# Router scores as dot products on VectorE instead of matmul passes on TensorE

## The edit

The score of a token is taken from the tokens themselves: DVE multiplies `x1` less its mean by the router weights, broadcast to all partitions, and sums (SD, one 128x512 instruction a tile); the sums of four tiles are multiplied by `rstd` (SM) and are the column `scol`. SC is now 4 PE transposes of `scol` broadcast, which give 512 columns of `srow`. SCOL and the split router weights are gone. The buffer `acc_sb` is gone too: AC copies the PV sums straight to `ht`, and HE scales them there.

```diff
+    def dot(f, b, i):
+        return [("SD", f, b, i)] + ([("SM", f, b, i // TC)] if i % TC == TC - 1 else [])
...
         for i in range(NT):
             out += [("T", 0, b, i)] + ([("NO", 0, b, i + 2)] if i + 2 < NT else [])
-            out += [("SC", 0, b, i // TC)] if i % TC == TC - 1 else []
-            out += [("WS", 1)] if i == TC else []
+            out += dot(0, b, i) + ([("SC", 0, b, i // TC)] if i % TC == TC - 1 else [])
+            out += [("WS", 0)] if i == TC else []
...
-        out += added(4) + [("NO", 2, b, 0), ("NO", 2, b, 1)] + more(maxima, 6)
-        out += added(5) + turn(0) + added(6) + more(gathered, 1) + turn(1) + added(7) + turn(2)[:1] + more(turned, 1)
+        out += added(4) + [("NO", 2, b, 0), ("NO", 2, b, 1)] + more(maxima, 6) + dot(1, b, 0)
+        out += added(5) + turn(0) + dot(1, b, 1) + added(6) + more(gathered, 1) + turn(1) + dot(1, b, 2)
+        out += added(7) + turn(2)[:1] + dot(1, b, 3) + more(turned, 1)
         out += ([("W2", b + 2, "q", 0)] if b + 2 < B else [])
         out += layer(1, b, 0) + turn(3)[:1] + scales(2, b, 1) + [("NO", 2, b, 4), ("NO", 2, b, 5)]
-        out += layer(1, b, 1) + turn(4) + turn(5) + [("SC", 1, b, 0)] + more(maxima, 7) + turn(6) + turn(7)
-        out += layer(1, b, 2) + [("SC", 1, b, 1)] + more(maxima, 8) + layer(1, b, 3) + [("SCOL", 1, b)] + more(gathered, 0)
+        out += layer(1, b, 1) + turn(4) + turn(5) + [("SC", 1, b, 0)] + dot(1, b, 4) + more(maxima, 7) + turn(6) + turn(7)
+        out += dot(1, b, 5) + dot(1, b, 6) + layer(1, b, 2) + dot(1, b, 7) + more(maxima, 8) + layer(1, b, 3)
+        out += [("SC", 1, b, 1)] + more(gathered, 0)
...
             chunks = groups[3]
-            chunks[0] += [("SC", 0, b + 1, 0)]
-            chunks[2] += [("SC", 0, b + 1, 1)]
-            chunks[4] += [("SCOL", 0, b + 1)]
             for i in range(NT):
-                chunks[5 + i] += [("RT", 0, b + 1, i)]
-            chunks[13] += [("RF", 0, b + 1)] + [("GX", 0, b + 1, i) for i in range(NT)]
+                chunks[i // 2] += dot(0, b + 1, i)
+                chunks[6 + i] += [("RT", 0, b + 1, i)]
+            chunks[3] += [("SC", 0, b + 1, 0)]
+            chunks[5] += [("SC", 0, b + 1, 1)]
+            chunks[14] += [("RF", 0, b + 1)] + [("GX", 0, b + 1, i) for i in range(NT)]
...
+                        eng.dma_start(wr[:], w_router.rearrange("(o e) -> o e", o=1).broadcast_to([P, E])).then_inc(wr_in, 16)
...
                 elif k == "AC":
                     act.wait_ge(pv_done, nth["PV", *e[1:4], LAST_TILE[e[3]]])
-                    if nth[e] > 1:
-                        act.wait_ge(heads_ready, nth[e] - 1)
-                    copy(acc_sb[:], bank(("PV", *e[1:4], 0))).then_inc(ac_ready, 1)
+                    b, g, c = e[1:]
+                    if b:
+                        act.wait_ge(x1_ready, x1_nth["CB", 1, b - 1, NC * g + c])
+                    copy(ht[:, g, c * BANK:(c + 1) * BANK], bank(("PV", *e[1:4], 0))).then_inc(ac_ready, 1)
...
                 elif k == "SC":
                     f, b, c = e[1:]
-                    pe.wait_ge(split, 2)
-                    pe.wait_ge(tl_ready, nth["T", 2 * f, b, TC * (c + 1) - 1])
-                    passes(bank(e), (wr_h, wr_l), nt_of(2 * f, b), NK, lambda w, n: w[:, n:n + 1].broadcast_to([P, P]),
-                           lambda t, n: t[:, TC * c:TC * (c + 1), n, :]).then_inc(sc_done, 1)
-                elif k == "SCOL":
-                    f, b = e[1:]
-                    pe.wait_ge(srow_ready, nth["SC", f, b, 1])
-                    for i in range(NT):
-                        m = eng.matmul(bank(e)[:, i:i + 1], srow[0:1, P * i:P * (i + 1)], ident[0:1, 0:1], start=True, stop=True,
-                                       is_transpose=True)
-                    m.then_inc(scol_done, 1)
+                    pe.wait_ge(scol_ready, nth["SM", f, b, c])
+                    for n in range(TC):
+                        m = eng.transpose(bank(e)[:, n * P:(n + 1) * P], scol[:, TC * c + n:TC * c + n + 1].broadcast_to([P, P]),
+                                          ident[:])
+                    m.then_inc(sc_done, 1)
...
-                elif k == "SCOL":
-                    dve.wait_ge(scol_done, nth[e])
-                    nc.vector.tensor_copy(scol[:], bank(e)[:, 0:NT]).then_inc(scol_ready, 1)
+                elif k == "SD":
+                    f, b, i = e[1:]
+                    dve.wait_ge(wr_in, 16)
+                    settled()
+                    latents = b + 1 if f and b + 1 < B else b if f else b - 1
+                    if latents >= 0:
+                        dve.wait_ge(v_done, nth["V", latents, NT - 1])
+                        dve.wait_ge(k_done, nth["K", latents, NQ - 1, NC - 1])
+                    step(nc.vector.scalar_tensor_tensor(out=junk[:, 0, 0:E], in0=x1[:, i, :], scalar=mv[:, i, 0:1], in1=wr[:],
+                                                        op0=ALU.subtract, op1=ALU.mult, accum_out=dots[:, i:i + 1]))
+                elif k == "SM":
+                    f, b, c = e[1:]
+                    own = slice(TC * c, TC * (c + 1))
+                    dve.wait_ge(rstd_ready, nth["RS", 2 * f, b, c])
+                    settled()
+                    nc.vector.tensor_tensor(scol[:, own], dots[:, own], rstd[:, 2 * f, own], ALU.mult).then_inc(scol_ready, 1)
                 elif k == "RT":
                     f, b, i = e[1:]
-                    dve.wait_ge(scol_ready, nth["SCOL", f, b])
+                    dve.wait_ge(scol_ready, nth["SM", f, b, NC - 1])
                     dve.wait_ge(srow_ready, nth["SC", f, b, NC - 1])
...
-                    nc.vector.tensor_tensor(ht[:, g, c * BANK:(c + 1) * BANK], acc_sb[:], rden[:], ALU.mult
-                                            ).then_inc(heads_ready, 1)
+                    heads = ht[:, g, c * BANK:(c + 1) * BANK]
+                    nc.vector.tensor_tensor(heads, heads, rden[:], ALU.mult).then_inc(heads_ready, 1)
```

More of the change, by code:

```diff
@@ L116, in front @@
             out += scales(0, b, c)
-        out += [("WS", 0), ("NO", 0, b, 0), ("NO", 0, b, 1)]
+        out += [("NO", 0, b, 0), ("NO", 0, b, 1)]
         for i in range(NT):
             out += [("T", 0, b, i)] + ([("NO", 0, b, i + 2)] if i + 2 < NT else [])
-            out += [("SC", 0, b, i // TC)] if i % TC == TC - 1 else []
-            out += [("WS", 1)] if i == TC else []
+            out += dot(0, b, i) + ([("SC", 0, b, i // TC)] if i % TC == TC - 1 else [])
+            out += [("WS", 0)] if i == TC else []
         return out
@@ L130, in project @@
     def project(b, left):
-        out = [] if b else [("F", 0, b, 0), ("F", 0, b, 1), ("SCOL", 0, b)]
+        out = [] if b else [("F", 0, b, 0), ("F", 0, b, 1)]
         out += [("G", 0, b, 0), ("G", 0, b, 1)]
-        out += [] if b else [("WS", 2), ("WS", 3), ("WS", 4)] + [("RT", 0, b, i) for i in range(NT)] + [("RF", 0, b)]
+        out += [] if b else [("WS", 1), ("WS", 2), ("WS", 3)] + [("RT", 0, b, i) for i in range(NT)] + [("RF", 0, b)]
         out += [] if b else [("GX", 0, b, i) for i in range(NT)]
         out += layer(0, b, 2) + layer(0, b, 3) + summed(b, 0) + summed(b, 1)
-        out += layer(0, b, 4) + summed(b, 2) + summed(b, 3) + scales(1, b, 0) + ([] if b else [("WS", 5)])
+        out += layer(0, b, 4) + summed(b, 2) + summed(b, 3) + scales(1, b, 0) + ([] if b else [("WS", 4)])
         out += layer(0, b, 5) + summed(b, 4) + [("NO", 1, b, 0)]
@@ L326, in macaron @@
             own = banks[e] = take("A", 0, 6, 1)
-        elif (k in ("SC", "SCOL") or k == "F" and e[3] < 2) and e[1] == 0 and e[2] > 0:
+        elif (k == "SC" or k == "F" and e[3] < 2) and e[1] == 0 and e[2] > 0:
             own = banks[e] = take("F", 4, 2, 1)
-        elif (k in ("T", "SC", "SCOL", "F") and e[1] == 0) or (k == "T" and e[1] == 1 and e[3] < TC):
+        elif (k in ("T", "SC", "F") and e[1] == 0) or (k == "T" and e[1] == 1 and e[3] < TC):
             own = banks[e] = take("G", 0, 6, 1)
@@ L334, in macaron @@
             own = banks[e] = [e[3]]
-        elif k in ("T", "SC", "SCOL", "F", "O"):
+        elif k in ("T", "SC", "F", "O"):
             own = banks[e] = take("B", 4, 4, 1)
@@ L369, in macaron @@
         wkv_h, wkv_l = sb("wkv_h", [P, HD], F32R), sb("wkv_l", [P, HD], F32R)
-        wr_h, wr_l = sb("wr_h", [P, NK], F32R), sb("wr_l", [P, NK], F32R)
+        wr = sb("wr", [P, E])
         region = [top[0] + 32768 * n for n in range(3)]
@@ L382, in macaron @@
         raw_kv = over("raw_kv", region[0] + 26624, [P, HD])
-        raw_r = over("raw_r", region[0] + 28672, [P, NK])
         minus_f = over("minus_f", region[0] + 28704, [P, 1])
@@ L394, in macaron @@
         lat_h, lat_l = over("lat_h", row_at, [P, T], F32R), over("lat_l", row_at + 4096, [P, T], F32R)
-        acc_sb, rden = sb("acc_sb", [P, BANK]), sb("rden", [P, BANK])
+        rden = sb("rden", [P, BANK])
         rc = sb("rc", [P, BANK // DH, 1])
@@ L405, in macaron @@
```

(45 more changed lines are left out.)

## The computation

```python
def _L0_ffn_ref(x, w_router, w_block):            # x: (8, 1024, 512), CAPACITY_RATIO = 0.75
    B, L, D = x.shape
    k = max(1, int(L * CAPACITY_RATIO))
    scores = jnp.einsum('bld,d->bl', x, w_router)
    _, top_idx = jax.lax.top_k(scores, k)
    selected = jnp.take_along_axis(x, top_idx[:, :, None], axis=1)
    processed = jax.nn.gelu(jnp.einsum('bkd,de->bke', selected, w_block))
    return x.at[jnp.arange(B)[:, None], top_idx].set(processed)

x = x + 0.5 * _L0_ffn_ref(_layernorm(x), w_router, w_block)
x = x + _L0_attn_ref(_layernorm(x), ...)     # causal attention, 16 heads of 32, 64 latents, T = 1024
x = x + 0.5 * _L0_ffn_ref(_layernorm(x), w_router, w_block)
```

## Where the time went without the edit

| | before |
|---|---|
| median of 3 runs | 2589.89 us (2589.05 to 2590.61) |
| the profiled execution's own time | 2591.08 us |
| its span | 2589.4 us |
| PE busy | 2348.7 us (91%) |
| PE weight load (PEld) busy | 1457.0 us (56%) |
| DVE busy | 1719.9 us (66%) |
| ACT busy | 1181.7 us (46%) |
| POOL busy | 395.1 us (15%) |
| the chain that ended last | PE 69%, DVE 12%, issue 10%, ACT 6%, POOL 2% |

### Its profile

The page is one execution under the profiler, slowest core; times in us unless marked ns, Lnnn a source line. Parts: engine busy times, 40 slices in busy tenths (PEclk is TensorE's granted clock), DMA queues, the critical chain, the costliest instruction groups (busy, mean ns, idle before and its releaser), DMA issues.

```text
span 2589.4 us, 53629 instructions
## 1 busy us (share of the span) xinstructions
PE 2348.7 (91%) x21888; PEld 1457.0 (56%) x21888; DVE 1719.9 (66%) x4806; ACT 1181.7 (46%) x2071; POOL 395.1 (15%) x510
## 2 busy tenths in 40 slices
PE   6769999899989998899998999989999899998976
PEld 4534567445664556645575546654476545674445
DVE  4658656785667756686566865678656785567735
ACT  3325543464425643356433554445543455424542
POOL 0101211112101121111111101111111112101121
PEclk9879999999999999999999999999999899999998
DMA  3200021100201002010111101210021100301000
GB/s 122 98 2 2 2 85 47 66 2 8 92 34 66 3 18 82 33 67 2 35 64 50 51 2 66 66 66 3 2 83 49 66 2 2 98 1 67 2 1 33
DMA packets 70034, 106.20 MB, mean 41 GB/s; under 512 B 3104, under 2 KB 33312, under 8 KB 67744
## 3 DMA queue, kind: packets, MB, share of 16 engines
q1 hardware_dynamic: 69792, 102.77, 11.6%
HBM read 64.49 MB, written 37.75 MB: 39 GB/s over the span
## 4 chain that ended last, share of the span: by engine, by line
PE 69%; DVE 12%; issue 10%; ACT 6%; POOL 2%; DMA 0%; DVEq 0%; POOLq 0%; ACTq 0%
PE psum L722 25%; PE psum L735 18%; PE psum L841 9%; PE psum L848 7%; PE psum L738 4%; DVE psum L973 4%; ACT pr L703 4%; PE psum L764 3%; PE psum L749 3%; DVE part L971 2%; DVE junk L923 1%; POOL rstd L596 1%; DVE junk L921 1%; DVE qk L960 1%; DVE nt_l L909 1%
## 5 line engine op out<-in xcount | busy, mean ns | idle before, releaser
L703 ACT ACTIVATE pr<-psum 128x512 f32<-128x512 f32 x1152 | 617.6, 597 | 621.3 <-PE psum L738 621.1
L735 PE MATMUL psum<-qk,qk 32*128 32x512 f32 (+3 forms) x4608 | 511.4, 369 | 97.8 <-ACT pr L703 38.9
L973 DVE CUSTOM_DVE_ANT_0 psum<-psum,mask_b 128x512 f32<-128x512 f32 (+3 forms) x1024 | 473.1, 522 | 166.6 <-PE psum L749 165.1
L735 PEld LDWEIGHTS psum<-qk,qk 32*128 32x128 f32 x4608 | 320.6, 186 | 402.9 <-ACT pr L703 123.0
L749 PE MATMUL psum<-qk,qk 32*128 32x512 f32 (+3 forms) x4608 | 514.1, 373 | 29.1 <-DVE part L971 19.6
L971 DVE TENSOR_REDUCE part<-psum 128x1 f32<-128x512 f32 x512 | 325.2, 681 | 71.7 <-PE psum L749 69.9
L749 PEld LDWEIGHTS psum<-qk,qk 32*128 32x128 f32 x4608 | 312.7, 189 | 57.5 <-DVE part L971 26.1
L614 POOL TENSOR_SCALAR_AFFINE_SELECT pr<-pr 128x512 f32<-128x512 f32 x256 | 158.0, 635 | 1056.6 <-ACT pr L703 1056.6
L841 PE MATMUL psum<-pr,v_sb 128*32 128x512 f32 (+3 forms) x3072 | 312.4, 502 | 1.6 <-ACT acc_sb L622 1.6
L848 PE MATMUL psum<-pr,ones 128*32 128x512 f32 (+3 forms) x3072 | 306.1, 493 | 0.0
L643 ACT ACTIVATE norm<-x,nmr,rstd 128x512 f32<-128x512 f32 x192 | 152.4, 810 | 193.4 <-DVE nmr L903 193.4
(11 more groups left out here) (115 smaller groups left out, 3411.4 us busy)
## 6 DMA issues: line engine op xcount, KB each, us to landing
x<-x_dram SPq DMA_DIRECT2D x16, 1024.0 KB, 6.8
spill_x<-x SPq DMA_DIRECT2D x16, 1024.0 KB, 5.2
x<-spill_x SPq DMA_DIRECT2D x16, 1024.0 KB, 7.7
out_dram<-x SPq DMA_DIRECT2D x16, 1024.0 KB, 5.1
w_h<-scratch_o SPq DMA_DIRECT2D x28, 256.0 KB, 3.1
w_l<-scratch_o SPq DMA_DIRECT2D x28, 256.0 KB, 3.3
w_h<-scratch_q SPq DMA_DIRECT2D x6, 1024.0 KB, 4.9
w_l<-scratch_q SPq DMA_DIRECT2D x6, 1024.0 KB, 6.9
```

Source lines behind the costliest of these rows:

```text
L703: nc.scalar.activation(pr_of(b, g, u)[:, 2 * p + place, :], bank(e, place), ACT.Exp, scale=SCALE).then_inc(exp_ready, 1)
L735: eng.matmul(o, (k_h, k_h, k_l)[t][own, P * j:P * (j + 1)], (q_h, q_l, q_h)[t][own, queries], start=(t == 0 and at == 0), stop=False, skip ...
L973: m = nc.vector.tensor_tensor_reduce(scores, scores, mask_b[:, BANK - w:BANK], 1.0, FAR, ALU.add, ALU.max, top_of)
```

## Expected

TensorE was taken to set the pace, busy 91% of the span. Of at most 85 us, 8 x 3.8 in the back part and 8 x 4.8 in head group 3 made 69 us less: 2521 us, range 2502 to 2556.

## Measured

The kernel now needs 2.5% less time.

The changed kernel takes 2526.8 us (median of 4 runs, 2522.2 to 2528.0) against 2590.1 us (four runs): 63.3 us less, a ratio of 0.9753 with a 95% interval of 0.9736 to 0.9770.

The account below looks back on a forecast made before the run.

Parts of the forecast that it names:

- The ceiling of 85 us (16 layers at 5.3): TensorE's chain: router passes and small transposes, 6.5 us a layer, give way to transposes of 1.2 us; at most 85 us.
- a dot was priced at 0.85 us: VectorE: eight dots a layer at 0.85 us each, 6.8 us a layer and about 109 us in all.
- 4.8 us a layer predicted: Head group 3, first layer (f = 0): 5.3 us a layer off the chain, less 0.5 us given back.
- gave 0.5 back: Head group 3: ranks on a full VectorE start a chunk later, delaying selection but not products; 0.5 us a layer lost.
- 3.8 us a layer predicted: Back part, second layer (f = 1): 5.3 us a layer off the chain, less 1.5 us given back.
- the dots stand in order ahead of the low parts of the transposes, and I give back 1.5 us: Back part: most dots hide on VectorE, but they precede the transposes' low parts; 1.5 us a layer lost.
- room on VectorE (4.65 us busy of 8): Back part: VectorE is busy 4.65 us of 8 while TensorE is full, so most of the dots hide.
- The strongest way to be slower: Both places: dots delay maxima, low parts and ranks, VectorE takes the chain; 24 us slower, 2614 us; slower given 0.06.

## Review

### Why the prediction was nearly right in size and wrong on one mechanism

**The main cause.** The kernel is 63 us faster since TensorE no longer makes 384 router passes, which lay on its path with no wait in them: twelve took 2.97 us, and four transposes in their place take 0.58. Head group 3, with the scores of the first layer, went from 38.57 to 33.24 us a sequence, and the stretch with the scores of the second, from the last output addition to the next first exponential, from 32.50 to 26.28. With the buffer part of the change alone (PV sums copied straight to their place) the kernel took 2590.7 us against 2592.6 of the kernel before in the same runs, so by the interval at most 4.4 us come from there. With the dots added too and the passes kept it took 2595.3, so the dots are nearly free where TensorE is full: 4.7 us above the run without them. From that kernel to the changed one only the passes give way to transposes, with the order around them, and that step is worth 67 us, give or take 5, by the two ratios to the kernel before (1.0011 and 0.9753).

**The ceiling of 85 us (16 layers at 5.3) held.** It isn't reached with the full ranks, but with the ranks of the second layer cut short in both kernels (each token counted against its own 128 columns alone, 5.3 us of VectorE's work a sequence instead of 13.7) the change was worth 87.6 us (2540.2 to 2452.6), give or take 6.5. Four transposes were priced at 0.59 us and take 0.58; a dot was priced at 0.85 us and takes 0.83. The Trainium skill, in "TensorE: Matmul & The Clock Gate", Part 4, gives some 275 ns for one 128x128 transpose inside a kernel. This trace agrees, with 273 ns for one; it also shows that four in a row take 0.58 us and not 1.1, since they overlap.

**Head group 3: 4.8 us a layer predicted, 5.3 measured.** I took 5.3 us for the passes and gave 0.5 back, for ranks that start later behind the dots. The passes gave more and the give-back was about right in size: without any dots group 3 takes 32.8 us, 5.7 less than before, and with them 33.2. That 0.4 us goes with the dots, not with the ranks' later place, which is the same without dots; with the passes kept they cost nothing there (38.56 against 38.54 us).

**The back part: 3.8 us a layer predicted, on a wrong reason.** From the last output addition to the second unit of the next head group 0 (a unit is four exponentials) the mean goes from 47.85 to 44.04 us, 3.8 us less; counted from the first addition it is 3.6. But the step "the dots stand in order ahead of the low parts of the transposes, and I give back 1.5 us" failed. From the first addition to the first exponential the changed kernel takes 49.2 us and 49.3 without the second layer's dots, against 55.3 of the kernel before: 6.1 us gained, more than the 5.3 I had for the passes, so nothing is lost there. It is lost in the first unit of head group 0: 15.35 us before, 17.77 after. VectorE counts the ranks of the second layer for 13.7 us at the end of every sequence, and the maxima that free the next products' banks stand behind them in its order. In the sequence that I followed TensorE waited 4.1 us for these in the kernel before and waits 6.6 now: it reaches the seam between the two sequences 6 us sooner, the ranks start only 4 us sooner (the first tile's third count stands 22.1 us behind the last addition, 26.1 before). What I saw as room on VectorE (4.65 us busy of 8) was read from one stretch; the stretch that held the ranks, 763.0 to 779.5 us, was full already in the kernel before, 15.6 us busy of 16.5. The profile shows it as VectorE's ranks in the chain right behind the small transposes, in the kernel before. I had read those rows and priced only TensorE's. That 3.8 us came out was luck: the loss had about the size that I had given to something else.

The proof is the short ranks: with them TensorE has no wait on VectorE's maxima in that unit of the changed kernel, the unit takes 8.2 us, and head group 0 differs by 0.3 us between the two kernels instead of 3.15. The granted clock of that unit, 0.78 before and 0.71 after, was 1.00 in both, so the clock's part of the loss in the unit (0.7 of its 2.7 us in the sequence followed) goes with the wait: in the kernel before, the clock fell to half at 773.4 us, while TensorE waited for the maxima until 775.6, and was back at its full level at 780.2, behind work without a wait. The Trainium skill, in "TensorE: Matmul & The Clock Gate", Part 1, says that an idle TensorE is given 1.2 GHz and a busy one 2.4; the trace agrees with that fall and that rise. This wait is not the only thing that lowers the clock, though: with short ranks it falls to half just behind the unit in both kernels, when TensorE had worked 2.4 of the last 4 us and waited 1.6 for an exponential.

**What of the dots costs.** Without the second layer's dots the change took 2511.7 us, 15 us less. They are part of what fills VectorE ahead of the ranks, but not all: counted from the first output addition the ranks then start 1.3 us sooner and wait 0.76 us for the score row, as TensorE makes its transposes one gelu product later than it made the passes. The second unit of head group 0 comes 1.7 us sooner, which is 11.6 us in the seven places, and the last sequence gives 2.1 more. So these dots cost about the 1.5 us that I had given back, through the ranks and not through the low parts. With short ranks nothing of this cost shows, since the whole 87.6 us was there with the dots in place; no run took them away there.

**The sum: 69 predicted, 63 measured.** The two savings came out near their forecasts: the first layer gave 39.6 us (37.3 in head group 3 and 2.3 at the start) for 38, and the back part with the first unit 28.6 us (seven times 3.6, and 3.1 in the last sequence) for 30. The 6 us lie mostly in two places that my sum didn't have: head group 0 behind its first unit, which takes 36.9 us a sequence for 36.2 (5 us in all), and the very first head group 0, 1.2 us. Between head group 3 and the first addition 3.9 us are gained and 2.1 lost. The 0.7 us goes with the granted clock. In both kernels that part of head group 0 takes 34.8 to 35.1 us in the sequences where its clock is 1.00, 36.4 to 36.6 at 0.95 and 37.5 to 39.3 at 0.91; the kernel before has one of seven at 0.91, the changed one four. With short ranks it is the same (36.5 to 37.2 us), so it isn't the ranks' wait; what lowers the clock there stays open. So does the 0.55 us a sequence gained behind group 3, which is there without any dots too. The strongest way to be slower, VectorE taking over the chain in both places, happened in one of them and only in part.

### What to carry to other kernels

Work taken off a full TensorE is worth its whole chain time in the stretch where it stood, and it is kept only as far as the other engine's last block before the next meeting point moves too: ask what starts that block, and by how much sooner. Look for the meeting point one stretch behind the change; here it was in the next sequence's first unit, in code that the change doesn't touch. An engine's idle share before such a block says nothing on the block itself, and two limits that lie close together hide each other: to find the second, cut the block in both kernels and compare the pair. By the Trainium skill ("Perfetto Trace Analysis", Optimization Strategies), when the matmul engine is idle for other engines, those that block the path are to be improved; here that is the 13.7 us of ranks: cutting them short was worth 50 us in the kernel before and 74 us in the changed one.

### What the runs showed that I had not expected

The ranks of one layer, cut on VectorE from 13.7 us to 5.3 us of work a sequence, were worth nearly as much as the router change in the kernel before (0.9804, some 50 us) and more in the changed one (from 0.9753 to 0.9468, 74 us). Part of that is the clock. With TensorE waiting for the ranks the granted clock was 0.78 and 0.71 of 2.4 GHz over the first unit of head group 0, a mean of its two levels; without the wait it was 1.00 there, and over the whole run it went from 0.965 to 0.975 in the kernel before and from 0.957 to 0.970 in the changed one.
